# Softmax exponentials in natural layout, with the transposes done by DMA, in a fused attention and feed-forward block

## What was changed

- The transposed scores, the split of the maxima and their extra rows are gone. The exponentials are taken from the natural scores, in 16 instructions of 256 columns with the row maximum as bias, into `Pn`, and then transposed into `PT` (`turn_p`). The factor of 1/8 moves into the copy of q.
- From segment 3 on (`TP`) the exponentials, and from segment 4 on (`TURN`) the normalised input, the attention output and `skT`, are transposed by DMAs issued by the sync engine. Earlier ones are transposed by TensorE and copied out of PSUM.
- The feed-forward runs one segment behind (`LAG = 1`) instead of two, and `rr` is doubled. The step `final` is gone. There is a second `vg` buffer.
- The betas are loaded as one row, gated there, and spread over the partitions by three matmuls.
- The last row tile (`FINAL`) is squared, summed and stored in two halves.
- Matmuls whose result is not used (`keep_busy`) stand at the start, and the order strings of all steps are new.

```diff
-LAG = 2
-NXT = LAG + 3
+LAG = 1
+TURN = 4
+TP = 3
+NXT = 5
 NAT = LAG + 2
 PI_2 = float(np.pi / 2)
 EPS = 1e-5
+FINAL = (NSEG - 1, 1)
+LN8 = float(np.log(8.0))
...
+    Pn = [sbt(f"Pn{u}", [128, 2048], BF16) for u in range(2)]
...
+    rr = [[sbt(f"rr{i}{u}", [128, 1024], BF16)[:, :] for u in range(2)] for i in range(2)]
...
+    T["betas"] = sp.dma(lambda e: e.dma_start(lns[0:1, 0:512], bet_d[0:1, :]), d_c[1])
...
+    def gate_spread():
+        hi, mid, low = rr[0][0][0:1, 0:512], rr[0][0][0:1, 512:1024], rr[0][1][0:1, 0:512]
+        pe.after(T["gparts"], T["pool0"], m0free[0])
+        for n, part in enumerate((hi, mid, low)):
+            t = pe.put(lambda e, part=part, n=n: e.matmul(M0[:, 0:512], ones_r[:, :], part,
+                                                          start=(n == 0), stop=(n == 2)), sig=(n == 2))
+        T["gspread"] = t
+        dve.after(t)
+        dve.put(lambda e: e.tensor_scalar(omg[:, :], M0[:, 0:512], -1.0, 1.0, ALU.mult, ALU.add))
+        g4 = M0[:, 0:512].rearrange("p (j r c) -> p j r c", r=2, c=64)
         gt3 = gt[:, :].rearrange("p (j c) -> p j c", c=65)
         dve.put(lambda e: e.tensor_copy(gt3[0:64, :, 0:64], g4[0:64, :, 0, :]))
-        T["g"] = dve.put(lambda e: e.tensor_copy(gt3[64:128, :, 0:64], g4[64:128, :, 1, :]), sig=True)
+        T["g"] = m0free[0] = dve.put(lambda e: e.tensor_copy(gt3[64:128, :, 0:64], g4[64:128, :, 1, :]), sig=True)
...
     def transp(c, u):
+        dst = xnT[c % NXT][:, :].rearrange("p (k n) -> p k n", k=NKT)[:, :, 128 * u:128 * u + 128]
+        if c >= TURN:
+            sp.after(T["xn", c, u], T.get(("ffd", c - NXT)))
+            T["xnT", c, u] = T["xt", c, u] = sp.dma(
+                lambda e: e.dma_start_transpose(dst, xn[:, 1024 * u:1024 * u + 1024]), d_t[u])
+            return
...
-    def half_copies(src, dst, dslots, token, free):
...
+            act.after(t, T.get(("S", b - 2)))
+            T["qT", b] = act.put(lambda e: e.activation(qT[b % 2][:, :], Dp[k][:, :], AF.Identity, scale=0.125), sig=True)
+            act.after(T.get(("sq", b - 1)), T["cb"])
+            T["eq", b] = dfree[k] = act.put(lambda e: e.activation(eq[:, :], Dp[k][:, :], AF.Exp, bias=cb[:, 4:5]), sig=True)
...
     def sk_natural(b):
+        if b >= TURN:
+            sp.after(T["sk", b], T.get(("mem", b - 1)))
+            T["skn", b] = T["skt", b] = sp.dma(lambda e: e.dma_start_transpose(
+                skn[:, :].rearrange("p (g c) -> p g c", c=128), skT[:, :]), d_t[2])
+            return
...
+    vgs = [t.rearrange("p (u h c) -> p u h c", u=2, c=66) for t in (vg[:, :], stg[0][:, 0:528].bitcast(BF16))]
+
+    def vg_of(b):
+        return vgs[(b + 1) % 2 if b >= TURN else 0]
...
-    def shift_split(a):
-        hl = mhl[:, :].rearrange("p (u c) -> p u c", u=2)[:, :, 64:80]
-        nm3 = nm[:, :].rearrange("p (u c) -> p u c", u=2)
-        dve.after(T["nm", a], T.get(("mT", a - 1)), T["pool0"])
-        t = dve.put(lambda e: e.tensor_copy(hl[:, :, 0:8], nm3), sig=True)
-        dve.after(t)
-        T["mhl", a] = dve.put(lambda e: e.tensor_tensor(hl[:, :, 8:16], nm3, hl[:, :, 0:8], ALU.subtract), sig=True)
-
-    def shift_rows(a):
-        pe.after(T["mhl", a], m1free[0])
-        for u in range(2):
-            t = pe.put(lambda e, u=u: e.transpose(M1[0:80, 128 * u:128 * u + 128], mhl[:, 80 * u:80 * u + 80],
-                                                  ident[:, :]), sig=(u == 1))
-        T["mT", a] = t
-        rows = qA[64:80, :].rearrange("p (h c) -> p h c", h=8)
-        if a <= LAG:
-            act.after(t, T.get(("ST", a - 1)))
-            T["m", a] = m1free[0] = act.put(lambda e: e.activation(
-                rows, M1[64:80, 0:256].unsqueeze(1).broadcast_to([16, 8, 256]), AF.Identity), sig=True)
+        act.after(T["nm", a], T.get(("Pr", a - 1, j)))
+        for n in range(4):
+            h = 4 * p + n
+            bank, sl = h % 2, (h % 4) // 2
+            t = act.put(lambda e, h=h, g=2 * bank + sl: e.activation(
+                Pn[u][:, 256 * h:256 * h + 256], M0[:, 256 * g:256 * g + 256], AF.Exp,
+                bias=nm[:, o + g:o + g + 1]), sig=(n == 3))
+        T["P", a, j] = m0free[0] = t
+
+    def turn_p(a, j):
+        u, p = j // 2, j % 2
+        dst = PT[:, :].rearrange("p (g n) -> p g n", n=256)[:, 8 * p:8 * p + 8, 128 * u:128 * u + 128]
+        src = Pn[u][:, 1024 * p:1024 * p + 1024]
+        if a >= TP:
+            sp.after(T["P", a, j], T.get(("AV", a - 1, u)))
+            T["PT", a, j] = T["Pr", a, j] = sp.dma(lambda e: e.dma_start_transpose(dst, src), d_p[j])
             return
-        dve.after(t, T.get(("m", a - 1)))
-        T["msb", a] = m1free[0] = dve.put(lambda e: e.tensor_copy(m_sb[64:80, :], M1[64:80, 0:256]), sig=True)
-        sp.after(T["msb", a], T.get(("ST", a - 1)))
-        T["m", a] = sp.dma(lambda e: e.dma_start(rows, m_sb[64:80, :].unsqueeze(1).broadcast_to([16, 8, 256])), d_m)
+        pe.after(T["P", a, j], m1free[0])
+        for g in range(8):
+            t = pe.put(lambda e, g=g: e.transpose(M1[:, 128 * g:128 * g + 128], src[:, 128 * g:128 * g + 128],
+                                                  ident[:, :]), sig=(g == 7))
+        T["Pr", a, j] = t
+        rows = M1[:, :].rearrange("p (g n) -> p g n", n=128)
+        if p == 0:
+            dve.after(t, T.get(("AV", a - 1, u)))
+            T["PT", a, j] = m1free[0] = dve.put(lambda e: e.tensor_copy(dst, rows), sig=True)
+        else:
+            act.after(t, T.get(("AV", a - 1, u)))
+            T["PT", a, j] = m1free[0] = act.put(lambda e: e.activation(dst, rows, AF.Identity), sig=True)
...
-    def scores_t(a, q):
-        pe.after(T["m", a], *T["qA", a], *T["kA", a], T["sel"], m0free[0])
-        for hh in range(2):
-            h = 2 * q + hh
-            for kt in range(2):
-                t = pe.put(lambda e, hh=hh, h=h, kt=kt: e.matmul(
-                    M0[:, 512 * hh + 256 * kt:512 * hh + 256 * kt + 256],
-                    kA[0:80, 256 * h + 128 * kt:256 * h + 128 * kt + 128],
-                    qA[0:80, 256 * h:256 * h + 256], start=True, stop=True), sig=(hh == 1 and kt == 1))
-        T["ST", a] = t
-        act.after(t, T.get(("AV", a - 1)))
-        T["PT", a] = m0free[0] = act.put(lambda e: e.activation(
-            PT[:, 1024 * q:1024 * q + 1024], M0[:, :], AF.Exp, scale=0.125), sig=True)
-
     def attend(a, u):
-        pe.after(T["PT", a], T["vg", a], m0free[0])
...
     def att_turn(a, u):
+        dst = aT[a % NAT][:, :].rearrange("p (k n) -> p k n", k=4)[:, :, 128 * u:128 * u + 128]
+        if a >= TURN:
+            sp.after(T["att", a, u], T.get(("wo", a - NAT)))
+            T["aT", a, u] = T["attt", a, u] = sp.dma(
+                lambda e: e.dma_start_transpose(dst, att[u][:, :]), d_t[3 + u])
+            return
...
+        if (f, u) == FINAL:
+            T["wo", f] = t
+            o = 512 * half
+            xs = xr_sb[f % 2][:, 1024 * u + o:1024 * u + o + 512]
+            dve.after(t, T["xr", f])
+            T["r1", f, u, half] = dfree[k] = dve.put(
+                lambda e: e.tensor_tensor(xs, Dp[k][:, o:o + 512], xs, ALU.add), sig=True)
+        elif half == 1:
...
-        w_b, dst, nm_ = ((cos_b, rr[u], "rr"), (sin_b, ii[u], "ii"))[w]
+        w_b, dst, nm_ = ((cos_b, rr[f % 2][u], "rr"), (sin_b, ii[u], "ii"))[w]
...
-            act.after(t, T.get(("ss", f - 1, u)), T["fw", 7] if w else None)
+            o = 512 * half
+            act.after(t, T.get(("ss", f - 1, u)))
+            T["ii", f, u, half] = dfree[k] = act.put(
+                lambda e: e.activation(dst[:, o:o + 512], Dp[k][:, o:o + 512], AF.Square), sig=True)
+        elif n == 3:
+            T["ffd", f] = t
+            act.after(t, T.get(("ss", f - 1 if w else f - 2, u)), T["fw", 7] if w else None)
             T[nm_, f, u] = dfree[k] = act.put(lambda e: e.activation(dst, Dp[k][:, :], AF.Square), sig=True)
...
+    def magnitude_half(f, half):
+        u, o = 1, 512 * half
+        dve.after(T["rr", f, u], T["ii", f, u, half], T["ln_last",])
+        t = dve.put(lambda e: e.tensor_tensor(
+            ss[:, o:o + 512], rr[f % 2][u][:, o:o + 512], ii[u][:, o:o + 512], ALU.add), sig=True)
+        act.after(t, T["fin_last",])
+        t = act.put(lambda e: e.activation(lns[:, o:o + 512], ss[:, o:o + 512], AF.Ln, bias=cb[:, 2:3]), sig=True)
+        act.after(t)
+        T["mg", f, u, half] = act.put(lambda e: e.activation(
+            lns[:, o:o + 512], lns[:, o:o + 512], AF.Exp, scale=0.5), sig=True)
...
+    def keep_busy(n):
+        k = dunit()
+        pe.after(T["ident"], T["pool0"], dfree[k])
+        for i in range(2 * n):
+            t = pe.put(lambda e: e.matmul(Dp[k][:, 0:512], ident[:, :], v1[:, 0:512], start=True, stop=True),
+                       sig=(i == 2 * n - 1))
+        dfree[k] = t
...
     def step(i, order):
         seg = {"a0": i - 1, "a": i, "b": i + 1, "c": i + 2, "c2": i + 4,
-               "f0": i - LAG - 1, "f": i - LAG, "f1": i - LAG + 1}
```

(148 more changed lines are left out.)

31 lines of the change are left out of this document (9 added, 22 removed).

## What the kernel has to compute

```python
def step(carry, inp):                      # over 16 segments of L = 256 rows
    mem, z = carry
    q_s, k_s, v_s = inp                    # [b, H=8, 256, 64]
    sq = jax.nn.elu(q_s) + 1.0
    att_mem = sq @ mem / (sq @ z)
    sk = jax.nn.elu(k_s) + 1.0
    mem = mem + jnp.einsum('bhlk,bhlv->bhkv', sk, v_s)
    z = z + sk.sum(axis=-2, keepdims=True).transpose(0, 1, 3, 2)
    att_dot = softmax(jnp.einsum('bhik,bhjk->bhij', q_s, k_s) * scale, axis=-1)
    att = gate * att_mem + (1.0 - gate) * (att_dot @ v_s)     # gate = sigmoid(betas)
    return ((mem, z), att)

def ffn(x):                                # theta, phi: 1024 x 1024
    real = jnp.einsum('bti,io->bto', x, jnp.cos(theta + theta_noise))
    imag = jnp.einsum('bti,io->bto', x, jnp.sin(phi + phi_noise))
    return jnp.sqrt(real * real + imag * imag)

xn = _layernorm(x, axis=-1)
x = x + attention(xn) @ Wo + ffn(xn)
```

## Baseline

| what | value |
|---|---|
| time, median of 3 runs (lowest to highest) | 653.92 us (653.2 to 673.92) |
| the profiled execution's own time | 653.45 us |
| its span, slowest core (all cores) | 651.9 us (645.2 to 651.9) |
| TensorE busy (PE) | 589.4 us, 90% |
| VectorE busy (DVE) | 408.6 us, 63% |
| ScalarE busy (ACT) | 337.6 us, 52% |
| chain that ended last | PE 81%, ACT 6%, DVE 4%, issue 4%, DMA 3% |
| DMA queue of the sync engine | 66.24 MB, 32.3% of 16 engines' time |

### Profiler output for the unedited kernel

One profiled execution on the slowest core, in us unless ns is written; L12 is line 12 of the kernel. 1 busy time (PEld: TensorE's weight loads), 2 busy tenths in 40 slices (PEclk: granted clock), 3 DMA queues, 4 the chain that ended last, 5 costly groups with the idle time before them and its releaser, 6 DMA issues.

```text
span 651.9 us, 12182 instructions; the slowest of 8 cores (645.2 to 651.9 us)
## 1 busy us (share of the span) xinstructions
PE 589.4 (90%) x4625; PEld 338.2 (52%) x4625; DVE 408.6 (63%) x693; ACT 337.6 (52%) x348; POOL 19.4 (3%) x29
## 2 busy tenths in 40 slices
PE   0667878979899999999999999999999999999894
PEld 0444546455454655656565646565555656444441
DVE  3566555566377575767676766757676766565333
ACT  2444566956445455456364544554554646454443
POOL 1022121000000000000000000000000000000000
PEclk9988787989899999999999999999999999999898
DMA  7999999741333433232332434333323121324031
GB/s 212 279 305 286 279 243 260 193 162 38 104 125 101 127 105 98 92 113 93 94 106 102 131 101 131 102 98 132 99 75 94 65 80 56 101 65 134 34 129 66
DMA packets 41275, 84.84 MB, mean 130 GB/s; under 512 B 3057, under 2 KB 21106, under 8 KB 41218
## 3 DMA queue, kind: packets, MB, share of 16 engines
q1 hardware_dynamic: 36338, 66.24, 32.3%
q0 software_dynamic: 4880, 17.83, 11.1%
HBM read 59.08 MB, written 16.78 MB: 116 GB/s over the span
## 4 chain that ended last, share of the span: by engine, by line
PE 81%; ACT 6%; DVE 4%; issue 4%; DMA 3%; SPq 1%; DVEq 0%; ACTq 0%
PE pd L602 32%; PE pd L348 18%; PE pd L582 8%; PE pd L427 7%; PE pm L528 4%; PE pm L450 3%; DMA cos_b<-wk 3%; PE pm L542 3%; PE pm L334 2%; ACT PT L534 1%; PE pm L558 1%; PE pm L408 1%; ACT lns L616 1%; PE pm L496 1%; DVE st L303 1%
## 5 line engine op out<-in xcount | busy, mean ns | idle before, releaser
L602 PE MATMUL pd<-cos_b,xnT 128*128 128x512 bf16 x512 | 123.7, 385 | 0.0
L602 PE MATMUL pd<-sin_b,xnT 128*128 128x512 bf16 x512 | 120.2, 379 | 2.5 <-ACT rr L609 1.3
L457 DVE TENSOR_REDUCE nm<-pm 128x4 f32<-128x1024 f32 x64 | 78.2, 1221 | 25.0 <-PE pm L450 24.5
L534 ACT ACTIVATE PT<-pm 128x1024 bf16<-128x1024 f32 x64 | 65.4, 1022 | 49.4 <-PE pm L528 49.4
L602 PEld LDWEIGHTS pd<-sin_b,xnT 128*128 128x128 bf16 x512 | 47.7, 97 | 54.2 <-issue 6.3
L602 PEld LDWEIGHTS pd<-cos_b,xnT 128*128 128x128 bf16 x512 | 48.4, 99 | 52.1 <-issue 6.1
L348 PE MATMUL pd<-xnT,wq_b 128*128 128x256 bf16 x512 | 70.7, 292 | 2.7 <-DVE wq_b L211 1.8
L348 PE MATMUL pd<-xnT,wk_b 128*128 128x256 bf16 x512 | 64.5, 282 | 4.0 <-ACT wk_b L209 4.0
L624 DVE TENSOR_TENSOR xr_sb<-xr_sb,lns 128x1024 f32<-128x1024 f32 x32 | 39.2, 1225 | 42.5 <-ACT lns L619 42.4
L427 PE MATMUL pd<-wv_b,xnT 128*128 128x512 bf16 x256 | 64.6, 386 | 0.0
L591 DVE TENSOR_TENSOR xr_sb<-pd,xr_sb 128x1024 f32<-128x1024 f32 x32 | 39.1, 1223 | 38.7 <-PE pd L582 36.8
(11 more groups left out here) (90 smaller groups left out, 630.9 us busy)
## 6 DMA issues: line engine op xcount, KB each, us to landing
x_sb<-x SPq DMA_DIRECT2D x32, 512.0 KB, 5.7
xr_sb<-x SPq DMA_DIRECT2D x16, 1024.0 KB, 6.2
y<-xr_sb SPq DMA_DIRECT2D x32, 512.0 KB, 2.7
qA<-qT SPq DMA_DIRECT2D x32, 128.0 KB, 2.5
kA<-kT SPq DMA_DIRECT2D x32, 128.0 KB, 2.5
xr_sb<-wq SPq DMA_DIRECT2D x2, 1024.0 KB, 11.6
cos_b<-wk SPq DMA_DIRECT2D x2, 1024.0 KB, 17.2
sin_b<-wv SPq DMA_DIRECT2D x2, 1024.0 KB, 19.1
```

Of the source, the lines that this page charges most:

```text
L457: T["nm", a] = m0free[0] = dve.put(lambda e: e.reduce_max(nm[:, o:o + 4], M0[:, :].rearrange("p (g c) -> p g c", c=256), axis=AX.X, negate ...
L534: T["PT", a] = m0free[0] = act.put(lambda e: e.activation(PT[:, 1024 * q:1024 * q + 1024], M0[:, :], AF.Exp, scale=0.125), sig=True)
L602: t = pe.put(lambda e, kt=kt: e.matmul(Dp[k][:, 512 * half:512 * half + 512], xt[:, 256 * kt + 128 * u:256 * kt + 128 * u + 128], w_b[:, 1 ...
```

## Measured

The kernel now needs 11.4% less time.

| what | before | changed |
|---|---|---|
| time, median | 654.12 us (4 runs) | 579.67 us (4 runs) |
| ratio to before, 95% interval | | 0.8863, 0.8843 to 0.8884 |
| span of the profiled execution, slowest core | 651.9 us | 577.6 us |
| PE, DVE, ACT busy | 589.4, 408.6, 337.6 us | 538.8, 376.4, 360.4 us |
| DMA queue of the sync engine | 66.24 MB, 32.3% | 82.89 MB, 56.2% |

The change is 11.4% faster. The forecast was 613 us with a range from 600, so the direction is right and the size is off by 33 us. In one of the four executions of each, 673.9 us long, some cores ran at a lower granted clock; all ratios leave such executions out.

A forecast was written before the change was run, and what follows sets the result against it. The prediction took TensorE to bound the steady stretch. From 653.9 us it took off 44.4 us of columns and added 4 us for new waits, giving about 613 us, range 600 to 640.

The forecast's parts named there:

- The sum of the columns: Transposed scores and transposes leaving TensorE: 13 segments of 1.76 us plus 12 of 1.79 us, 44.4 us in all.
- these columns come off the time one for one: Steady steps: what leaves TensorE lies wholly on the 35.52 us path of one step, so all 44.4 us were subtracted.
- TensorE's 99.74 us of 100: Steady stretch: TensorE bounds the kernel, busy 99.74 of 100 us at full clock, against VectorE 70.22 and ScalarE 52.33.
- the start, bound by loads, gains little: Start of the kernel: limited by loads, so little gain there; no size given.
- only moves work: Feed-forward lag on TensorE: changing it shifts work without removing any; no time was credited.
- One or two saved at the end by halves: End of the kernel: halves save one or two us, set against the new waits.
- I give back about 4 us for new waits: TensorE may wait for DMA transposes at the attention product or the projections, adding about 4 us.
- The feared side: DMA transposes at 5 us, nine in series, need 45 us per step, near 740 us; slower by over 2%: chance 0.08.

## Review

### Why the prediction was right in direction and 33 us short

**The main cause.** Moving the transposes to DMA and dropping the second, transposed scores takes 43.7 us of streaming away from TensorE, which is busy all the time in the steady stretch. The profiled execution became 74.3 us shorter. 43.7 of these are the columns, counted over the whole kernel; in the steady stretch they show as a step of 31.56 us in place of 35.52. The other 30.6 us are time in which TensorE did not stream at full rate and now does, 15.3 of them between 100 and 200 us and 11.9 behind 550 us. With all transposes put back on TensorE the kernel took 672.6 us, slower than the 654.1 of before, so without the DMA transposes nothing of the gain is left in these orders.

**Forecast and measurement, term by term.** The forecast took off 44.4 us of columns, gave back 4 for new waits, and put the start and the steps behind it at nothing. Measured were 43.7 of columns, 3.2 gained where 4 were given back, 15.5 up to 200 us and 11.9 at the end; that makes the 34 us by which the sum was short.

**The sum of the columns was right.** It added four groups of transposed scores at 0.44 us, and transposes of 0.90, 0.45 and 0.44 us per segment, over 12 or 13 segments, to 44.4 us; the columns counted in the two traces differ by 43.7.

**That these columns come off the time one for one was right only with the new orders.** The forecast took TensorE's 99.74 us of 100 as proof that nothing else was near. Two runs show otherwise. With the transposes of the normalised input, of skT and of the attention output moved to DMA in the old kernel (20.5 us of streaming), 7 us were gained. With these transposes left out altogether, so that there was no DMA to wait for, it was 5 us. The step settled at 34.7 us, held by a chain through both other engines' lists: product with v, sum of squares, logarithm, exponential, final sum, row maximum, next scores. In the kernel before, that chain ended less than 0.1 us ahead of TensorE in every steady step, hidden behind a TensorE that was busy all the time; of the 1.8 us of transposes per step, the 0.9 that stood beside the chain became waiting. In the changed kernel the score groups stand 5 to 13 us apart with feed-forward between them, and TensorE is busy for 100.00 of 100 us. The new data path under the old orders has no measured time, so how the credit divides between the natural exponentials and the orders stays open.

**The step that failed was "the start, bound by loads, gains little", and with it that the shorter feed-forward lag "only moves work".** The first is true of the first 100 us, where both kernels lose 54 us. But the forecast stopped there and put the steps behind it at nothing. Between 100 and 200 us TensorE was busy for 89.35 us at a clock of 0.93 and is now for 98.73 us at 1.00. Of the 19.5 us lost there before, 10.7 were idle, most of it ahead of the transposed scores and the product with v, and 12.0 us of work at the half clock cost 6.0. After the change no half-clock stretch is left from 97 us to the last matmul, and 1.3 us are idle between 100 and 200 us. Two things are shown to carry this. The feed-forward of the first segment stands between the attention's waits one step earlier: with its cosine half moved two steps on, the kernel took about 4 us longer. And the transposes must be on DMA: with all of them on TensorE and the early feed-forward kept, 23.6 us were lost in this stretch instead of 4.2. The unused matmuls of the start are worth 3.3 us, measured by leaving them out; these lie in the first 100 us. How the 15.3 us divide among the causes is not pinned down; the removed copies of q and k, which took 9.0 and 14.2 us to land while the weights were loading, are a further candidate by the trace alone.

**"One or two saved at the end by halves" was near for the halves, but the end gave 11.9 us.** From the last feed-forward matmul to the end of the span the trace shows 9.0 us before and 6.6 now, so the halves gave about 2.4 us. The last output projection now stands behind that feed-forward, and so TensorE's last matmul ends 4.9 us before the end of the span, against 9.0. The rest comes off the last steps, which before held 4.0 us of idle time, 3.0 of it one wait for exponentials, and 3.4 us at the half clock at 606 us; the changed kernel has neither. This was read, not tested: a last tile in one piece has no measured time.

**"I give back about 4 us for new waits" had the wrong sign.** Between 200 and 550 us the lost time fell by 3.2 us. The transposes land in a median of 3.2 to 4.8 us, and TensorE waits for none of them.

**The feared side did not come.** Nine transposes by DMA per step at 5 us each in series would have made 45 us per step; they overlap, at a DMA share of 0.69. (Twelve such steps are 114 us more than twelve of 35.5, which is near 768 us and not 740 as the forecast had it.)

### What to carry to other kernels

An engine that is busy for 99.7% does not show how far below the next limit lies: look at how long before its use each result of the other engines was ready, and which work of the busy engine fills that stretch. Work that is taken out beside such a chain only becomes waiting, so reorder together with the removal. Move a transpose to a DMA queue not only for the columns: an engine that transposes for itself also stands in its own list until the data is ready. And price the steps between the start and the steady stretch by themselves, by busy time and granted clock, since here 27 of the 74 us came from the steps outside the steady stretch without a column being removed.

### What the runs showed of the hardware

A transpose of 256 KB by DMA landed 3.2 to 3.3 us after its issue, and one of 128 KB after 4.8, where a plain copy of 128 KB took 2.5. 52 + 24 + 12 transposes of 256 KB and 24 of 128 KB are 26.2 MB. What they took of the DMA engines is seen best against the run with every transpose back on TensorE, whose span is 670.5 us and which moved the same but for these. The sync engine's queue there, and in the changed kernel, whose span is 577.6 us (packets, MB, share of 16 engines' time):

```profile
q1 hardware_dynamic: 17028, 56.66, 24.2%
```

```profile
q1 hardware_dynamic: 123012, 82.89, 56.2%
```

That is 26.2 MB in 162 us of all 16 engines' time, about 160 GB/s. The Trainium skill gives 261 GB/s for transposes with a non-contiguous middle dimension (DMA: Bandwidth & Descriptors, Latency and other measured facts); this trace stays below that. The difference is also 106 thousand packets, of about 250 bytes on average, and the changed kernel's page shows them:

```profile
DMA packets 127944, 101.42 MB, mean 176 GB/s; under 512 B 107794, under 2 KB 107795, under 8 KB 127892
```

Splitting one exponential of 1024 columns into four of 256 was cheaper than its mean duration says. A single one lasts 479 ns, but they overlap, and four took 1.57 us against 1.02 for the one of before:

```profile
L479 ACT ACTIVATE Pn<-pm,nm 128x256 bf16<-128x256 f32 x256 | 100.6, 479 | 36.0 <-DVE nm L473 35.6
```
